# Row maxima taken by half groups of heads, and the attention prologue rearranged, in a four-layer hybrid kernel

## The chip, the cores and the metric

The kernel runs on one core of a Trainium2 chip. The metric is the device time of one execution in microseconds; three executions of the kernel before gave a median of 1833.4 us.

## The reference, cut to what matters

Four layers follow each other on x of 4 x 1024 x 256: attention with 16 heads of 16 columns, a mixture of experts, a state-space layer, and the same mixture of experts again, each behind a layer norm and added to x. Only the attention is touched by the change:

```python
x = jnp.transpose(query, (1, 0, 2)).reshape(sq * b, h)
mixed = x @ Wqkv.T
...
attn = jnp.einsum('gqd,gkd->gqk', q, k) * norm
attn = jax.nn.softmax(attn, axis=-1)
ctx = jnp.einsum('gqk,gkd->gqd', attn, v)
...
out = ctx @ Wproj.T + bproj
```

Each of the 64 pairs of batch and head is a softmax over 1024 keys for 1024 queries.

## The kernel before

The attention works on 16 *quads* (4 batches x 4 quads of 4 heads), numbered q. A quad is one group of 16 *steps* `ks`: two halves of 512 queries (`ks // 8`), and in each eight tiles of 128 keys (`ks % 8`). In a step TensorE makes four score products (one a head, L1124; keys are the weights, 512 queries move), ScalarE takes their exponentials out of PSUM into PB (L845), and TensorE weighs the values with those of the step before (L1136).

Softmax needs each query's maximum ahead of the exponential. So every quad also has *row scores* (L1111): queries are the weights, 512 keys move, and VectorE takes the maximum along the row (L1614) into one column of MX. A quad has 64 such units: 4 heads x 8 query tiles x 2 halves of the keys. Three PSUM banks (3 to 5) hold row scores, so TensorE can be at most three units ahead of VectorE. When all 64 are taken, `minus_maxima` pairs the halves and negates (L1618), TensorE transposes the result (L1117), `split_maxima` splits it on VectorE into three bfloat16 parts by four operations (L1624 to L1630), and `load_maxima` on SyncE (L451) puts the parts as three more contraction rows under the queries in QS. The score products then have the maximum subtracted already.

Queries and keys stand in *stacks* QS and KS, also in bfloat16 parts: 6 x 16 rows make a product of float32 quality. For each quad `project_qk` makes 128 rows (64 of queries, 64 of keys) of 512 tokens in bank 7 (L1091), ScalarE writes the high part to HML (L826), VectorE the remainder to R (L1603), GpSimd splits R in two (`split`, L622 and L624), and SyncE copies the parts into the stacks by 12 DMAs of 128 KB, a query and a key load in turn (`load_stacks`, L444 and L445). HML is one buffer, so ScalarE's next high part waits until all loads of the last quad have landed.

All that runs in hand-written order, by semaphores. `STEP_ORDER` fixes the order of a step on TensorE, with four row scores between the score products and value products. `max_units_of` says which four: up to step 12 those of the next quad, from step 13 on the first twelve of the one after. `shared_bank_uses` lists the side jobs that use PSUM bank 7, each behind a step: projections for the quad after next ("qk", behind steps 2 and 4), the value projections of the next batch ("v", last quad of a batch), transposes of normalized tokens ("ln", second quad), transposes of the context ("ctx") and of the maxima ("max", behind step 13). Each waits on `misc_free`, which counts the jobs that left the bank. In a batch's first quad VectorE also takes the statistics of the next batch's tokens, in its second it normalizes them.

The *prologue* ahead of the first group does the same for quads 0 and 1 at once: four pairs of tiles are normalized, transposed and copied to XNT, all through bank 7; then come the projections of quad 0, the values (which read XB, a copy of the activations made by a DMA, L436), the projections of quad 1, the 64 units of quad 0, and the first 12 of quad 1.

## Time and profile before

| | us |
|---|---|
| three executions | 1831.46, 1833.40, 1833.43 (median 1833.4) |
| the profiled execution | 1832.13 |
| its span in the profile | 1830.4 |
| TensorE busy | 1730.0 (95%), 8958 matrix instructions |
| VectorE busy | 1261.5 (69%) |
| ScalarE busy | 937.9 (51%) |
| GpSimd busy | 512.4 (28%) |

The attention fills about the first half of the span. Busy shares are averages over stages with different limits; the timeline and windows of a stage tell what limits it. "Idle before" in a row is the time in which the engine stood still ahead of an instruction, with what ended it. Matrix instructions overlap, so TensorE's durations can be longer than the distance of their starts.

### The profile page before, as it was taken

Reading aid. Unit: us, or ns where it says so; the run is one execution under the profiler, and the core shown is the slowest. Engines: PE = TensorE matmul, PEld = TensorE weight load, DVE = VectorE, ACT = ScalarE, POOL = GpSimd, SP = SyncE. Lnnn points to the kernel's source line nnn. Section 1 sums busy time; section 2 is a strip of 40 time slices with the busy share of each in tenths; the row PEclk is TensorE's granted clock in tenths of the full one; section 3 lists DMA queues with packets and bytes.
Section 4 is the critical chain, followed back from the end, with each engine's and each line's share of the span. In section 5 each row is a group of like instructions: output and inputs, shape, how many; then the busy total and the mean of one; then the engine's idle time right before and its main releaser. Section 6 shows DMA issues by size and latency. Waiting matters only on the chain.

```text
span 1830.4 us, 27304 instructions
## 1 busy us (share of the span) xinstructions
PE 1730.0 (95%) x8958; PEld 873.2 (48%) x8959; DVE 1261.5 (69%) x2453; ACT 937.9 (51%) x1848; POOL 512.4 (28%) x602
## 2 busy tenths in 40 slices
PE   4999999999999999999999899997999999989998
PEld 2123333233423333332265599653747464646995
DVE  2888888988788988889155533576676776764334
ACT  1057766777667776677833233245373636323331
POOL 2411110211111001110311566210616060634661
PEclk9589999999999999999999999998999999999999
DMA  5232223233212322220212322410000000043226
GB/s 108 35 59 29 43 24 59 36 40 54 36 35 25 59 36 36 35 36 1 93 64 98 107 90 91 136 47 29 1 30 1 14 14 23 0 161 104 93 89 198
DMA packets 63192, 103.80 MB, mean 57 GB/s; under 512 B 10737, under 2 KB 39538, under 8 KB 62834
## 3 DMA queue, kind: packets, MB, share of 16 engines
q1 hardware_dynamic: 53682, 80.24, 20.4%
q0 software_dynamic: 7680, 20.98, 3.7%
q10 hardware_dynamic: 1728, 1.27, 0.2%
q8 instruction: 58, 0.95, 0.2%
q14 instruction: 44, 0.36, 0.1%
HBM read 44.39 MB, written 23.07 MB: 37 GB/s over the span
## 4 chain that ended last, share of the span: by engine, by line
PE 76%; POOL 7%; DVE 6%; issue 5%; ACT 3%; DMA 1%; SPq 0%; DVEq 0%; POOLq 0%; ACTq 0%
PE ps L1136 14%; PE ps L1111 13%; PE ps L1124 12%; PE ps L1361 4%; PE ps L1091 3%; PE ps L1453 3%; PE ps L1313 3%; PE ps L1267 3%; PE ps L1443 3%; PE ps L1272 3%; DVE MX L1614 2%; PE ps L1371 2%; POOL experts_y L708 2%; POOL XR L703 2%; POOL G L752 1%
## 5 line engine op out<-in xcount | busy, mean ns | idle before, releaser
L845 ACT ACTIVATE PB<-ps 128x512 f32<-128x512 f32 x1024 | 544.3, 600 | 257.2 <-PE ps L1124 256.1
L1614 DVE TENSOR_REDUCE MX<-ps 128x1 f32<-128x512 f32 x1024 | 637.7, 681 | 34.2 <-PE ps L1111 29.1
L1111 PE MATMUL ps<-KS,QS 96*128 96x512 bf16 x1024 | 408.8, 401 | 1.8 <-DVE MX L1614 1.4
L1124 PE MATMUL ps<-QS,KS 99*128 99x512 bf16 x1024 | 346.0, 381 | 4.3 <-ACT PB L845 4.1
L1136 PE MATMUL ps<-PB,VQ 128*32 128x512 f32 x2048 | 275.7, 605 | 0.2
L1111 PEld LDWEIGHTS ps<-KS,QS 96*128 96x128 bf16 x1024 | 100.0, 98 | 327.8 <-DVE MX L1614 271.9
L1124 PEld LDWEIGHTS ps<-QS,KS 99*128 99x128 bf16 x1024 | 99.1, 98 | 133.4 <-ACT PB L845 67.6
L1361 PE MATMUL ps<-XRT,WT 128*128 128x128 f32 x1280 | 156.1, 275 | 3.0 <-DVE WT L1877 3.0
L1361 PEld LDWEIGHTS ps<-XRT,WT 128*128 128x128 f32 x1280 | 149.4, 192 | 3.5 <-issue 1.9
L622 POOL TENSOR_TENSOR HML<-R,zeros 128x512 bf16<-128x512 f32 x32 | 40.8, 1274 | 344.9 <-DVE R L1603 344.9
L630 POOL TENSOR_TENSOR VQ<-VS,zeros 128x512 f32<-128x512 f32 x16 | 20.3, 1270 | 308.3 <-PE ps L1136 254.2
L703 POOL DMA_INDIRECT XR<-experts_x,IDX x80 | 81.2, 1015 | 80.8 <-PE ps L1352 64.0
L1883 DVE TENSOR_TENSOR HT<-ps,SGR 128x256 f32<-128x256 f32 x80 | 34.0, 425 | 96.1 <-ACT SGR L931 96.1
L708 POOL DMA_INDIRECT experts_y<-YS,IDY x80 | 80.6, 1007 | 36.8 <-issue 20.2
L1136 PEld LDWEIGHTS ps<-PB,VQ 128*32 128x32 f32 x2048 | 40.8, 108 | 98.1 <-ACT PB L845 79.3
L1925 DVE SCALAR_TENSOR_TENSOR XC<-XPRE,taps,XC 128x1024 f32<-128x1024 f32 x60 | 76.0, 1284 | 15.8 <-ACT XC L962 14.3
L1877 DVE COPY WT<-ARENA 128x1024 f32 x80 | 56.6, 708 | 43.2 <-issue 43.1
L931 ACT ACTIVATE SGR<-ps 128x256 f32<-128x256 f32 x80 | 30.7, 384 | 108.6 <-PE ps L1361 108.6
L1371 PE MATMUL ps<-WD,HT 128*128 x320 | 82.5, 380 | 0.3 <-DVE HT L1883 0.3
L999 ACT ACTIVATE XN<-G 128x512 f32<-128x512 f32 x32 | 20.2, 631 | 110.2 <-POOL G L752 110.2
L1453 PE MATMUL ps<-XNT,wci 128*128 (+1 forms) x160 | 71.0, 596 | 4.1 <-ACT XPRE L957 4.1
L1091 PE MATMUL ps<-XNT,wqk 128*128 128x512 f32 x128 | 65.5, 637 | 9.7 <-DVE R L1603 8.2
(244 smaller groups left out, 2425.1 us busy)
## 6 DMA issues: line engine op xcount, KB each, us to landing
QS<-HML SPq DMA_DIRECT2D x96, 128.0 KB, 6.3
KS<-HML SPq DMA_DIRECT2D x96, 128.0 KB, 6.6
ARENA<-in_w_gu SPq DMA_DIRECT2D x16, 512.0 KB, 6.8
experts_x<-XS SPq DMA_DIRECT2D x16, 512.0 KB, 2.9
XS<-experts_y SPq DMA_DIRECT2D x16, 512.0 KB, 5.0
XIN<-in_x SPq DMA_DIRECT2D x16, 256.0 KB, 4.4
XB<-XNT SPq DMA_DIRECT2D x4, 1024.0 KB, 4.8
X<-in_x SPq DMA_DIRECT2D x4, 1024.0 KB, 9.9
```

Of the source, the lines that this page charges most:

```text
L703: pool.indirect_dma_start(XR[:, t % 4, :], None, xs_dram, bass.IndirectOffsetOnAxis(IDX[:, t:t + 1], 0)).then_inc(xr_in[t % 4], 16)
L708: pool.indirect_dma_start(ys_dram, bass.IndirectOffsetOnAxis(IDY[:, y:y + 1], 0), YS[:, y % Y_SLOTS, :], None).then_inc(y_stored[y % Y_SLO ...
L845: act.activation(PB[:, ks % 2, m, :], ps[:, (step * QH + m) % SCORE_BANKS, :], ACT.Exp, scale=float(HD) ** -0.5).then_inc(exp_done, 1)
L1091: mm = pe.matmul(ps[:, 7, :], wqk[:, kt, j, :], XNT[:, kt, ds(b * XCOLS + (PAD + half * HALF), HALF)], start=(kt == 0), stop=(kt == KT - 1))
L1111: pe.matmul(ps[:, ROW_BANK + unit % ROW_BANKS, :], QS[0:ROWS, j, m, qt * P:(qt + 1) * P], KS[0:ROWS, j, m, kh * HALF:(kh + 1) * HALF], sta ...
L1124: pe.matmul(ps[:, n % SCORE_BANKS, :], KS[0:SROWS, j, m, kt * P:(kt + 1) * P], QS[0:SROWS, j, m, half * HALF:(half + 1) * HALF], start=Tru ...
L1136: mm = pe.matmul(ps[32 * m:32 * m + 32, 6, :], VQ[:, j % 2, kt, m, :], PB[:, ks % 2, m, :], start=(kt == 0), stop=(kt == TB - 1))
L1361: mm = pe.matmul(ps[:, 2 + v, m * P:(m + 1) * P], WT[:, v, kt, m * P:(m + 1) * P], XRT[:, v, kt, :], start=(kt == 0), stop=(kt == KT - 1))
L1371: mm = pe.matmul(ps[:, 6 + v, 0:D], HT[:, v, ft, :], WD[:, ds(e, 1), ft, :].rearrange("p a f -> p (a f)"), start=(ft == 0), stop=(ft == FT ...
L1453: mm = pe.matmul(ps[:, k % 2, :], wci[:, kt, CT_ORDER[ct], :], XNT[:, kt, ds(b * XCOLS + (PAD + half * 512), 512)], start=(kt == 0), stop= ...
L1614: dve.tensor_reduce(MX[:, n:n + 1], ps[:, ROW_BANK + (q * MAX_UNITS + n) % ROW_BANKS, :], AX.X, ALU.max).then_inc(max_taken, 1)
L1925: dve.scalar_tensor_tensor(XC[:, tile, :], XPRE[:, ct % 2, k:k + S], taps[:, tile, k:k + 1], XC[:, tile, :], ALU.mult, ALU.add).then_inc(t ...
```

## The change

Maxima are now taken by *half groups* g = 2 q + half: a unit list of 32 (4 heads x 4 query tiles x 2 key halves) instead of 64, and with it a reduction, a transposition, a split and three loads for each half (16 rows instead of 32). A half group's chain stands behind steps 5 and 13 of a quad. The scores of a half wait for its own maxima only, at steps 0 and 8. The first group's prologue has 32 units and then 12 of the second half. QS is laid out by halves, and queries are loaded by halves (18 DMAs a quad instead of 12, the query loads of 64 KB); the second half of the queries has its own semaphore. QS and KS have three slots instead of four.

In the prologue the four transposed pairs go to banks 7, 6, 5 and 4, the first projection stands between pairs 1 and 2, the projections alternate between banks 7 and 6, the value projections between banks 0, 1 and 2, and quad 0 is split on VectorE (`first_split`). The values read XNT; XB and its loads are gone. SyncE loads quad 1's stacks behind the first maxima, VectorE takes quad 1's remainders between the first row maxima, and GpSimd fills the ones rows of KS before its splits. The value projections of later batches stand behind steps 6, 7, 8 and 10 instead of 5 to 8.

The diff, cut to its core:

```diff
+STACKS = 3
...
-MAX_UNITS = QH * TB * 2
+MAX_UNITS = QH * TB
+PAIRED = MAX_UNITS // 2
...
-STEP_UNITS = MAX_UNITS // KS_STEPS
-MAX_STEP = 12
-EARLY_UNITS = STEP_UNITS * (KS_STEPS - 1 - MAX_STEP)
+STEP_UNITS = MAX_UNITS // TB
+MAX_STEP = 4
+EARLY_UNITS = STEP_UNITS * (TB - 1 - MAX_STEP)
...
-def max_units_of(ks, quads_left):
-    if ks <= MAX_STEP:
-        ahead, first = 1, EARLY_UNITS + STEP_UNITS * ks
+def max_units_of(q, ks):
+    g, s = 2 * q + ks // TB, ks % TB
+    if s <= MAX_STEP:
+        ahead, first = g + 1, EARLY_UNITS + STEP_UNITS * s
     else:
-        ahead, first = 2, STEP_UNITS * (ks - MAX_STEP - 1)
-    return [(ahead, n) for n in range(first, first + STEP_UNITS)] if ahead <= quads_left else []
-def quads_left(j, last):
-    return NQ - 1 - j if last else NQ
+        ahead, first = g + 2, STEP_UNITS * (s - MAX_STEP - 1)
+    return [(ahead, n) for n in range(first, first + STEP_UNITS)] if ahead < 2 * NQ * NB else []
...
+def maxima_taken(g, n):
+    return g * MAX_UNITS + n + 1
...
-        uses += [(5 + g, "v", g) for g in range(4)]
+        uses += [(at, "v", g) for g, at in enumerate((6, 7, 8, 10))]
...
+    uses.append((MAX_STEP + 1, "max", 0))
     if not (last and j == NQ - 1):
-        uses.append((13, "max", 0))
+        uses.append((TB + MAX_STEP + 1, "max", 1))
...
-        XB = sb("XB", [P, KT, S], stack=att)
...
-        KS = sb("KS", [P, NQ, QH, S], BF16, stack=att)
-        QS = sb("QS", [P, NQ, QH, S], BF16, stack=att)
+        KS = sb("KS", [P, STACKS, QH, S], BF16, stack=att)
+        QS = sb("QS", [P, STACKS, 2, QH, HALF], BF16, stack=att)
...
-            def load_xb(b):
-                sp.dma_start(XB[:, :, :], XNT[:, :, ds(b * XCOLS + PAD, S)]).then_inc(xb_ready, 16)
...
-                sp.wait_ge(split_done, 2 * n)
-                for r in range(PARTS):
-                    rows = slice(HD * r, HD * r + HD)
-                    sp.dma_start(QS[rows, j, :, :].rearrange("d m t -> d (m t)"), HML[0:P // 2, Q_PART[r], :]).then_inc(stack_ready[j], 16)
-                    sp.dma_start(KS[rows, j, :, :].rearrange("d m t -> d (m t)"), HML[P // 2:P, K_PART[r], :]).then_inc(stack_ready[j], 16)
...
+                slot = (n - 1) % STACKS
+                for half in range(2):
+                    sp.wait_ge(split_done, 2 * n - 1 + half)
+                    queries_in = late_queries[j] if half else stack_ready[j]
+                    for r in range(PARTS):
+                        rows = slice(HD * r, HD * r + HD)
+                        if half:
+                            sp.dma_start(KS[rows, slot, :, :].rearrange("d m t -> d (m t)"), HML[P // 2:P, K_PART[r], :]).then_inc(stack_ready[j], 16)
+                    for r in range(PARTS):
+                        rows = slice(HD * r, HD * r + HD)
+                        sp.dma_start(QS[rows, slot, half, :, :].rearrange("d m t -> d (m t)"),
+                                     HML[0:P // 2, Q_PART[r], half * HALF:(half + 1) * HALF]).then_inc(queries_in, 16)
...
             load_x(0)
-            sp.wait_ge(misc_free, PAIRS)
-            load_xb(0)
             load_stacks(0, 1)
+            load_maxima(0)
             load_stacks(1, 2)
-            load_maxima(0, 1)
...
-                    if j == 2 and not last:
-                        sp.wait_ge(v_ready, b * 4 + 4)
-                        sp.wait_ge(misc_free, b * BATCH_USES + (FIRST_USES + LN_USES))
-                        load_xb(b + 1)
+                    load_maxima(2 * (q + j) + 1)
                     if not (last and j >= 2):
                         load_stacks((j + 2) % NQ, q + (j + 3))
                     if not (last and j == NQ - 1):
-                        load_maxima((j + 1) % NQ, q + (j + 2))
+                        load_maxima(2 * (q + j) + 2)
...
-            split(0, 0, PAIRS)
-            split(0, 1, PAIRS + 1)
-            pool.wait_ge(misc_free, PAIRS + 6)
+            def ones_rows(slot):
+                if slot > 0:
+                    pool.wait_ge(ks_ones, slot)
+                pool.memset(KS[ROWS:P, slot, :, :], 1.0).then_inc(ks_ones, 1)
+            pool.wait_ge(ln0_rs, PAIRS)
+            for slot in range(STACKS):
+                ones_rows(slot)
+            pool.wait_ge(ks_ones, STACKS)
+            pool.wait_ge(misc_free, 6)
             values(0, 0)
-            split(1, 0, PAIRS + 6)
-            split(1, 1, PAIRS + 7)
-            pool.wait_ge(split_done, 4)
-            for j in range(NQ):
-                if j > 0:
-                    pool.wait_ge(ks_ones, j)
-                pool.memset(KS[ROWS:P, j, :, :], 1.0).then_inc(ks_ones, 1)
-            pool.wait_ge(ks_ones, NQ)
+            split(1, 0, 6)
+            split(1, 1, 7)
...
-            for n in range(2):
-                for half in range(2):
-                    act.wait_ge(qk_ready, 2 * n + half + 1)
-                    high_part(0, DMAS if n else None, half)
+            for k in range(PAIRS):
+                act.wait_ge(tr0_ready, 2 * k + 4)
+                act.activation(XNT[:, :, PAD + 2 * k * P:PAD + (2 * k + 2) * P], ps[:, 7 - k, :].rearrange("p (k c) -> p k c", k=KT),
+                               ACT.Copy).then_inc(tr0_out, 1)
+                if k == PAIRS // 2 - 1:
+                    act.wait_ge(qk_ready, 1)
+                    high_part(0, None, 0, 7)
+            act.wait_ge(qk_ready, 2)
+            high_part(0, None, 1, 6)
+            for half in range(2):
+                act.wait_ge(qk_ready, 3 + half)
+                high_part(0, DMAS, half, 7 - half)
...
+            def project_v(b, g, use, bank=7):
                 shared_bank(use)
-                pe.wait_ge(xb_ready, 16 * (b + 1))
...
-                        mm = pe.matmul(ps[:, 7, s * D:(s + 1) * D], XB[:, kt, t * P:(t + 1) * P], wv[:, kt, :],
+                        mm = pe.matmul(ps[:, bank, s * D:(s + 1) * D], XNT[:, kt, b * XCOLS + PAD + t * P:b * XCOLS + PAD + (t + 1) * P], wv[:, kt, :],
...
+                    pe.wait_ge(max_taken, maxima_taken(g, n - ROW_BANKS))
...
             for k in range(PAIRS):
-                first_transposes(0, k, k)
-            pe.wait_ge(w_att, 32)
+                if k == PAIRS // 2:
+                    pe.wait_ge(w_att, 32)
+                    pe.wait_ge(tr0_out, PAIRS // 2)
+                    project_qk(0, 0, 0, 0, 7)
+                for u in range(2):
+                    pe.wait_ge(xn0_ready, 2 * k + u + 1)
+                    for kt in range(KT):
+                        mm = pe.transpose(ps[:, 7 - k, (2 * kt + u) * P:(2 * kt + u + 1) * P],
+                                          XN0[:, u, kt * P:(kt + 1) * P], ident[:, :])
+                    mm.then_inc(tr0_ready, 1)
+            pe.wait_ge(tr0_out, PAIRS)
+            project_qk(0, 0, 1, 0, 6)
+            for g in range(4):
+                project_v(0, g, 3 if g == 3 else 0, g % 3)
             for half in range(2):
-                project_qk(0, 0, half, PAIRS + half)
-            for g in range(4):
-                project_v(0, g, PAIRS + 2 + g)
-            for half in range(2):
-                project_qk(0, 1, half, PAIRS + 6 + half)
+                project_qk(0, 1, half, 1 + half, 7 - half)
             pe.wait_ge(stack_ready[0], 16 * STACK_DMAS)
             for n in range(MAX_UNITS):
-                row_scores(0, 0, n)
-            transpose_maxima(1, PAIRS + 8)
-            pe.wait_ge(stack_ready[1], 16 * STACK_DMAS)
+                row_scores(0, n)
+            pe.wait_ge(late_queries[0], 16 * PARTS)
+            transpose_maxima(0, 8)
             for n in range(EARLY_UNITS):
-                row_scores(1, 1, n)
-            pe.wait_ge(ks_ones, NQ)
+                row_scores(1, n)
+            pe.wait_ge(ks_ones, STACKS)
...
-                    pe.wait_ge(nm_loaded[j], 48 * (b + 1))
...
+                        if ks % TB == 0:
+                            pe.wait_ge(nm_loaded[j], 48 * (2 * b + ks // TB + 1))
                         step = q * KS_STEPS + ks
-                        units = max_units_of(ks, quads_left(j, last))
+                        units = max_units_of(q, ks)
                         if units and ks == MAX_STEP + 1:
-                            pe.wait_ge(stack_ready[(j + 2) % NQ], 16 * STACK_DMAS * (b + ((j + 2) // NQ + 1)))
+                            pe.wait_ge(stack_ready[(j + 1) % NQ], 16 * STACK_DMAS * (b + ((j + 1) // NQ + 1)))
+                            pe.wait_ge(late_queries[(j + 1) % NQ], 16 * PARTS * (b + ((j + 1) // NQ + 1)))
...
-                        transpose_maxima(q + 2, base + n)
+                        transpose_maxima(2 * q + 1 + arg, base + n)
...
+            def first_split(half):
+                cols = slice(half * HALF, half * HALF + HALF)
+                dve.wait_ge(misc_free, half + 1)
+                dve.tensor_copy(HML[:, 1, cols], R[:, :]).then_inc(mid_done, 1)
+                dve.wait_ge(mid_done, half + 1)
+                dve.tensor_tensor(HML[:, 2, cols], R[:, :], HML[:, 1, cols], ALU.subtract).then_inc(split_done, 1)
...
-            remainder(0, 0)
-            remainder(0, 1)
+            for half in range(2):
+                remainder(0, half, 7 - half)
+                first_split(half)
             for g in range(4):
-                values_out(0, g)
-            remainder(1, 0)
-            remainder(1, 1)
+                values_out(0, g, g % 3)
             for n in range(MAX_UNITS):
                 row_max(0, n)
+                if n in (4, 8):
+                    remainder(1, n // 4 - 1, 8 - n // 4)
             minus_maxima(0)
-            split_maxima(0, PAIRS + 8)
+            split_maxima(0, 8)
...
+                        if ks < KS_STEPS:
+                            for g, n in max_units_of(q, ks):
+                                row_max(g, n)
+                            if ks % TB == MAX_STEP and 2 * q + ks // TB + 1 < 2 * NQ * NB:
+                                minus_maxima(2 * q + ks // TB + 1)```

TensorE in the prologue, the whole of it up to the first attention scores. `XN` are normalized tokens, `wqk` and `wv` projection weights; L1084, L1091, L1101, L1111 and L1117 before are L1172, L1105, L1114, L1125 and L1131 now. Before:

```order
L1084 MATMUL ps<-ident,XN 128x128 x16
L1091 MATMUL ps<-XNT,wqk 128x512 x4
L1101 MATMUL ps<-wv,XB 128x256 x16
L1091 MATMUL ps<-XNT,wqk 128x512 x4
L1111 MATMUL ps<-KS,QS 128x512 x64
L1117 MATMUL ps<-ident,NM 32x128
L1111 MATMUL ps<-KS,QS 128x512 x13
```

And now:

```order
L1172 MATMUL ps<-ident,XN 128x128 x8
L1105 MATMUL ps<-XNT,wqk 128x512 x2
L1172 MATMUL ps<-ident,XN 128x128 x8
L1105 MATMUL ps<-XNT,wqk 128x512 x2
L1114 MATMUL ps<-wv,XNT 128x256 x16
L1105 MATMUL ps<-XNT,wqk 128x512 x4
L1125 MATMUL ps<-KS,QS 128x512 x32
L1131 MATMUL ps<-ident,NM 16x128
L1125 MATMUL ps<-KS,QS 128x512 x13
```

One projection of quad 0 moved between the transposes, and half of the row scores moved behind the first attention scores.

SyncE in the prologue, from the first loads of x on (`XIN` is x, `HML` holds the split projections, `NMS` the split maxima); the second pair of rows of before stands six times for a quad. Before:

```order
L432 DMA XIN<-in_x 128x2x256 x4
L436 DMA XB<-XNT 128x2x1024 [waits misc_free]
L444 DMA QS<-HML 16x4x1024 [waits split_done]
L445 DMA KS<-HML 16x4x1024
L444 DMA QS<-HML 16x4x1024
```

And now, down to quad 1's first loads:

```order
L437 DMA XIN<-in_x 128x2x256 x4
L453 DMA QS<-HML 16x4x512 [waits split_done]
L453 DMA QS<-HML 16x4x512 x5
L449 DMA KS<-HML 16x4x1024 [waits split_done]
L449 DMA KS<-HML 16x4x1024 x5
L453 DMA QS<-HML 16x4x512 x6
L461 DMA QS<-NMS 1x16x128 [waits nm_hi]
L461 DMA QS<-NMS 1x16x128 [waits nm_mid]
L461 DMA QS<-NMS 1x16x128 [waits nm_split]
L453 DMA QS<-HML 16x4x512 [waits split_done]
L453 DMA QS<-HML 16x4x512 x5
```

The key loads moved into one run of six behind the first half's queries, and quad 1's loads moved behind the maxima's.

VectorE in the first group, from step 4's row maxima (`x8` before: steps 3 and 4) to step 6. `ST` are layer norm statistics, `R` the remainder of a projection, `MX`, `NM`, `NR` and `NMS` the maxima on their way. Before:

```order
L1614 TENSOR_REDUCE MX<-ps 128x1 [waits max_scored] x8
L1575 BN_STATS ST<-XIN 128x6 [waits x_in0]
L1575 BN_STATS ST<-XIN 128x6
L1603 TENSOR_TENSOR R<-ps,HML 128x512 [waits split_done,hi_done]
L1614 TENSOR_REDUCE MX<-ps 128x1 [waits max_scored,ln0_stat]
L1614 TENSOR_REDUCE MX<-ps 128x1 [waits max_scored] x3
L1579 BN_AGGR MV<-ST 128x2 x2
L1614 TENSOR_REDUCE MX<-ps 128x1 [waits max_scored] x4
L1575 BN_STATS ST<-XIN 128x6 [waits x_in1]
```

And now:

```order
L1648 TENSOR_REDUCE MX<-ps 128x1 [waits max_scored] x8
L1652 TENSOR_REDUCE NM<-MX 128x16 [waits max_taken]
L1600 BN_STATS ST<-XIN 128x6 [waits x_in0,nm_red]
L1600 BN_STATS ST<-XIN 128x6
L1628 TENSOR_TENSOR R<-ps,HML 128x512 [waits split_done,hi_done]
L1648 TENSOR_REDUCE MX<-ps 128x1 [waits max_scored,ln0_stat]
L1648 TENSOR_REDUCE MX<-ps 128x1 [waits max_scored] x3
L1604 BN_AGGR MV<-ST 128x2 x2
L1658 CAST NMS<-ps 16x128 [waits nmT_ready]
L1660 TENSOR_TENSOR NR<-ps,NMS 16x128 [waits nm_hi]
L1662 CAST NMS<-NR 16x128 [waits misc_free]
L1664 TENSOR_TENSOR NMS<-NR,NMS 16x128 [waits nm_mid]
```

The reduction of the maxima moved in ahead of the statistics, and the four operations that split them behind step 5's row maxima, where the next row maxima stood before.

## Rows read from the trace of the kernel before

**Rows 1.** Windows of two stretches: us, busy (x count), PEclk, DMA.

```profile
60.00:90.00 30.00, 29.04 (x49) 5.03 (x48) 30.00 (x51) 0.00 (x0) 10.87 (x8) 0.50 0.31 33
120.00:800.00 680.00, 677.63 (x3674) 226.25 (x3673) 583.95 (x1054) 468.90 (x891) 91.02 (x101) 1.00 0.28 39
```

**Rows 2.** Timeline of the prologue: start, us, engine, line, operation [idle before <-releaser].

```profile
10.81 0.60 ACT L817 ACTIVATE XNT<-ps 128x512 f32<-128x512 f32 x1
...
11.47 1.11 PE L1084 MATMUL ps<-ident,XN 128*128 128x128 f32 x4 [2.03 <-ACT XNT L817]
...
16.97 3.75 PE L1091 MATMUL ps<-XNT,wqk 128*128 128x512 f32 x4 [0.78 <-ACT XNT L817]
...
22.13 3.38 PE L1091 MATMUL ps<-XNT,wqk 128*128 128x512 f32 x4 [1.41 <-DVE R L1603]
...
26.92 1.99 PE L1101 MATMUL ps<-wv,XB 128*128 128x256 f32 x8 [1.41 <-DVE R L1603]
...
29.47 0.64 SPq L444 DMA_DIRECT2D QS<-HML  x1
...
38.03 1.99 PE L1091 MATMUL ps<-XNT,wqk 128*128 128x512 f32 x4 [0.78 <-DVE VS L1610]
...
45.39 0.60 ACT L826 ACTIVATE HML<-ps 128x512 bf16<-128x512 f32 x1 [19.24 <-DMA KS<-HML]
...
50.34 1.49 PE L1111 MATMUL ps<-KS,QS 96*128 96x512 bf16 x3
...
51.82 38.35 DVE L1614 TENSOR_REDUCE MX<-ps 128x1 f32<-128x512 f32 x64
...
54.53 14.20 POOL L644 MEMSET KS<- 32x4096 bf16 x4
```

**Rows 3.** Landings: key stack loads (L445), 20 to 60 us; maxima loads in the loop.

```profile
DMA to landing us min/median/max: 3.9/6.0/8.7
...
QS<-NMS SPq DMA_DIRECT2D x42, 8.0 KB, 1.9
```

**Rows 4.** Timeline: the first group's maxima, split and loaded, and the first score.

```profile
91.28 1.85 SPq L451 DMA_DIRECT2D QS<-NMS  x3
...
91.85 0.28 DVE L1630 TENSOR_TENSOR NMS<-NR,NMS 32x128 bf16<-32x128 f32 x1
...
98.64 1.06 PE L1124 MATMUL ps<-QS,KS 99*128 99x512 bf16 x2
```

**Rows 5.** Timeline: the maxima behind step 13, row scores of steps 14 and 16, TensorE.

```profile
828.21 0.27 PE L1117 MATMUL ps<-ident,NM 128*32 128x128 f32 x1
828.33 0.38 PE L1111 MATMUL ps<-KS,QS 96*128 96x512 bf16 x1
...
830.72 0.39 PE L1111 MATMUL ps<-KS,QS 96*128 96x512 bf16 x1
...
834.16 0.38 PE L1111 MATMUL ps<-KS,QS 96*128 96x512 bf16 x1
```

**Rows 6.** Timeline: step 5 behind a projection; then a layer norm group's.

```profile
802.14 0.38 PE L1111 MATMUL ps<-KS,QS 96*128 96x512 bf16 x1
...
802.97 0.69 DVE L1603 TENSOR_TENSOR R<-ps,HML 128x512 f32<-128x512 f32 x1 [1.87 <-ACT HML L826]
...
803.58 6.76 DVE L1614 TENSOR_REDUCE MX<-ps 128x1 f32<-128x512 f32 x11
...
594.68 0.75 DVE L1586 TENSOR_SCALAR XN<-XIN,MV,RS 128x256 f32<-128x256 f32 x2
```

**Rows 7.** Windows, the scores alone (L1124): six steps with row scores, six without.

```profile
841.15:858.20 17.05, 8.13 (x24) 2.26 (x24) 1.00 0.00 0
887.40:901.80 14.40, 7.26 (x24) 1.84 (x24) 1.00 0.27 86
```

**Rows 8.** Timeline: the bias added to X, and the first use of it.

```profile
883.43 18.01 POOL L681 TENSOR_TENSOR X<-X,bias_row 128x2048 f32<-128x2048 f32 x4 [45.42 <-DMA X<-in_x]
...
925.24 0.69 DVE L1723 TENSOR_TENSOR X<-ps,X 128x512 f32<-128x512 f32 x1 [1.99 <-PE ps L1223]
```

More of the change, by code:

```diff
@@ L163, in shared_bank_uses @@
     return sorted(uses, key=lambda use: use[0])
-FIRST_USES = PAIRS + 9
-LN_USES = sum(len(shared_bank_uses(j, False)) for j in range(2)) - 1
+FIRST_USES = 9
 BATCH_USES = sum(len(shared_bank_uses(j, False)) for j in range(NQ))
@@ L1659, in batch @@
                     q = b * NQ + j
-                    ahead = not (last and j == NQ - 1)
                     for ks in range(KS_STEPS + 1):
```

104 lines of the change are left out of this document (53 added, 51 removed).

## The prediction

> **What bounds the kernel now.** I read the windows first, to see where TensorE is the limit. From 120 to 800 us it is busy 677.63 of 680 us at the full granted clock, so in the attention loop every added TensorE instruction or wait is paid in full. From 60 to 90 us VectorE is busy all 30 us and the granted clock is 0.50, the lower of its two levels (1.2 GHz): there VectorE sets the pace [rows 1]. Then the timeline of the prologue, to see who waits for whom. TensorE and ScalarE take turns on one PSUM bank, so the first projection starts at 16.97; the split of the first quad ends on GpSimd and SyncE issues its stack loads from 29.47; ScalarE waits 19.24 us for the last of them, to 45.39; only then can the second quad be projected, and the row scores start at 50.34, after which 64 row maxima take 38.35 us on VectorE [rows 2]. The first attention score comes at 98.64 [rows 4]. The change works on this prologue and pays in the loop, so the sum has these two sides.
>
> **The change, part by part.**
>
> *Row scores start earlier.* With a bank for each pair of tiles, the second pair's transposes need not wait for the first copy (the 2.03 us of idle in the row at 11.47 go [rows 2]). ScalarE copies pair 0 from 10.81 to 11.41 and pair 1 behind it, to 12.0, and the first projection can run from 12.1: 3.75 us, to 15.9. Then the two left pairs of transposes at 1.11 us, to 18.1, ScalarE's copy at 0.60, and the second projection from 18.8. It took 3.38 at 22.13 and 1.99 at 38.03; I take 2.7, to 21.5. ScalarE's high part 0.60 and VectorE's remainder 0.69 [rows 6] bring 22.8. The split is now a cast and a subtraction on VectorE: the subtraction at the same 0.69, the cast between 0.28, as for an operation of 128 columns [rows 4], and 0.69, taken as 0.5: 24.0, against 29.47 before. Of the stack loads six key DMAs must land before the row scores; issued every 0.6 us, the last starts at 27.2. Such loads landed after 3.9 to 8.7 us [rows 3]; with fewer of them ahead I take 5: 32.2. TensorE meanwhile has four value projections and both of the next quad at 1.99 each: six times 1.99 from 21.5 is 33.5, which ends later. So row scores start at 33.5 and not 50.34: **16.8 us less**, between 14 (all loads at 8.7) and 19 (second projection at 1.99, no gaps).
>
> The trace shows VectorE's row maxima at an unchanged 0.60 while GpSimd's four memsets of KS run beside them [rows 2], but those read PSUM. The Trainium skill, "SBUF — State Buffer", section "SBUF: two separate sides", says that VectorE and GpSimd share one port pair and that an operation that takes it locks the other out until its end; VectorE's cast between two SBUF tiles may be such an operation. The three memsets left, 3.55 us each (14.20 over four), are moved ahead of the splits, to where the first casts fall. By that rule a cast would end up to 3.55 us later, the stack loads with it; they have 1.3 us of slack against TensorE, so the row scores would start up to 2.3 later and the whole would come to 1817.9. No row here shows such a wait; the sum goes by the row.
>
> *Half the row maxima.* 32 rather than 64 maxima stand ahead of the first group: 32 x 0.60 = 19.2 us less. The 12 early units behind them stay. New in that stream are the two remainders of the second quad, 2 x 0.69, which stood ahead of it before (the first maximum then came 1.48 us after the first row score, now about 0.8: 0.7 gained). The first of them waits for the late half of the queries: issued to 31.1, landed at 35 to 40, plus 0.60 on ScalarE; VectorE gets there at 37.3, so 0 to 3 us of wait; I take 0.6. Together **17.9 us less** (15.5 to 18.5). The first score then comes 34.7 us earlier, at about 64.
>
> *The second quad's stacks go later.* SyncE now issues them behind the three maxima loads, 18 DMAs at about 0.64, from 5.5 us ahead of the first score (91.28 + 1.85 = 93.13 against 98.64 [rows 4]) to 6 us behind it. ScalarE's next high part, at the end of step 2, waits for their last landing, 3.9 to 8.7 us behind the last issue: about 9.5 to 14.5 after the first score. Three steps of 2.84 [rows 7] and a projection of 1.99 bring TensorE there after 10.5, more at the lower clock. I take 0 and keep 0 to 4.
>
> *Sixteen more chains of maxima in the loop.* A chain at step 13 stretches the transposition and two steps of 2.84 to 834.16 - 828.21 = 5.95: 0.27 in all, 0.12 of it the transposition [rows 5]. That is the price where VectorE has caught up. The new chains stand at step 5, behind the second remainder. There VectorE starts at 803.58 with a backlog that it works off without a break for 11 maxima, 6.76 us [rows 6]. Four casts and subtractions at up to 0.28 [rows 4] put about 1.1 us into that backlog, behind the fourth maximum. The fifth would then end at 807.8, and the score that needs its bank is due at 802.14 + 2.84 + 0.12 + 2.39 (the fourth row score's place in a step, 830.72 - 828.33 [rows 5]) = 807.5. So TensorE waits 0.3, and the next ones some 0.3 more: with the transposition 0.8 a chain. In groups with layer norm on VectorE (a normalization of 0.75 stands in the same stretch [rows 6]) there is no slack left to eat: 1.1. In groups with value projections VectorE idles for them: 0.6. In the last two groups nothing is projected: 0.27. The sum is 6 x 1.1 + 3 x 0.8 + 3 x 0.6 + (0.8 + 0.8 + 2 x 0.27) = **12.9 us more**; ends are 16 x 0.27 = 4 and 16 x 1.5 (the chain, a reduction at no more than 0.28 and the transposition, all uncovered) = 24.
>
> *The same work at the end.* The 32 row scores taken from the prologue now fill the last three steps of the second last group and five of the last. A step with them takes 17.05 / 6 = 2.84, one without 14.40 / 6 = 2.40 [rows 7]: 8 x 0.44 = 3.5, and I add 0.5 for the context transposition and the chain of maxima that hid behind ScalarE in these steps: **4.0 us more**.
>
> *At nothing:* the dropped copy of the activations (its load was hidden behind some 30 us), value projections that read XNT (same shapes on TensorE), the smaller slots. The loads of X now queue behind maxima that come eight steps, some 20 us, later. The bias work that follows them, 18.01 us in four batches, started at 883.43; the first batch is used at 925.24 and the others after it [rows 8], so a start at about 903 still ends in cover. Without that cover what is late of the 18 would be paid.
>
> **Sum:** -16.8 - 17.9 + 0 + 12.9 + 4.0 = -17.8 us. The profiled execution took 1832.13; 1814.3 by its own clock. The median of the runs is 1.3 above it, so 1815.6.
>
> **Rivals.**
> *Chains that cost next to nothing.* If VectorE absorbs the new chains as it does those of step 13, they cost 4 and not 12.9: 1806.7. For it: 1.87 us of idle stand just ahead of the remainder. Against: the chain falls behind that idle time, into a run without any [rows 6].
> *A prologue at the lower clock.* Granted clock and durations go apart early on: the projection at 16.97 took twice that at 38.03. If TensorE stays at 1.2 GHz through the value projections, these take 4 x 3.98 and the second quad's 2 x 3.75 from 22.2: row scores start at 45.6, 12.1 us later than taken: 1827.7. Against: before, the pace had doubled by the value projection at 26.92, and TensorE is now given its work closer together.
> *Slower: the maxima land too late.* Each half group waits at its first step until three small loads are in. The chain ends about 807.2, the last load starts at about 807.5 and lands 1.9 later [rows 3], and step 8 begins at 802.14 + 3 x 2.84 + 0.8 = 811.5: a margin of 2.1. If these loads had to queue behind stack loads and landed as those do, after 6.0, the 16 half groups would wait 2.0 us each: 32 more, 1847.6. It turns the gain into a loss from a landing of 5.1 us on (17.8 / 16 = 1.1 of wait each). Against: SyncE is given them ahead of the 18 stack loads of the same group, and the ones before have landed by then.
> *The loop eats the gain.* The same sum breaks even where a new chain costs 0.8 + 17.8 / 16 = 1.9 us, above the 1.5 that its whole work comes to; so this needs a wait that I do not see.
>
> **How the numbers follow.** The forecast's mechanism has 0.74, the cheap chains 0.10, the slow prologue 0.08, the late maxima 0.05, and 0.03 is left for what I do not see. Within the forecast the ends of the terms (14 to 19, 15.5 to 18.5, 0 to 4, 4 to 24) do not all fall on one side; two thirds of each way give 1804 to 1827, which takes in the cheap chains and leaves out most of the slow prologue and the late maxima: 8 in 10. A measurement of this kernel tells some 0.2%, 3.7 us, from no change. Slower by more than that is the late maxima, 0.05; within it lie the upper ends and part of the slow prologue's spread, 0.06; faster 0.89.
>
> **What would show it.** Right: first row score near 33 us and first attention score near 64; 32 maxima in one run ahead of it; in the loop steps of 3 us and more behind step 5, shortest in the last batch; about 13 us more of loop up to the last group; no wait on the maxima's loads. Wrong: a first attention score after 70; TensorE idle at steps 0 or 8 of a group; value projections of 4 us in the prologue; ScalarE waiting on query loads in step 2 for more than 4 us; new chains that cost under 0.3 or over 1.5 us each.

## The result and the profile after

The changed kernel takes **1817.2 us** (median of 4 runs, 1817.0 to 1818.7) against 1833.4 for the kernel before: a ratio of 0.9914, 95% interval 0.9902 to 0.9926. The forecast was 1815.6. The profiled execution took 1816.96, its span 1815.2. So the total is near the forecast, but one step of the sum missed by 6 us, and smaller misses the other way made up for most of it.

The windows first, the same two kinds of stretch as in [rows 1]:

```profile
60.00:70.00 10.00, 7.89 (x16) 1.70 (x17) 9.28 (x19) 0.00 (x0) 0.00 (x0) 0.50 0.17 59
120.00:800.00 680.00, 671.72 (x3625) 225.10 (x3625) 585.34 (x1084) 462.88 (x877) 87.95 (x89) 1.00 0.20 34
```

The stretch at clock 0.50 under VectorE's maxima is still there, though it ends sooner, and the attention loop still belongs to TensorE: 671.72 of 680 us busy, 5.9 us less than before.

The timeline of the changed kernel's prologue and first group answers to [rows 2, 4]:

```profile
12.04 3.75 PE L1105 MATMUL ps<-XNT,wqk 128*128 128x512 f32 x4 [1.08 <-ACT XNT L837]
12.58 10.67 POOL L643 MEMSET KS<- 32x4096 bf16 x3
...
16.33 7.07 DVE L1611 TENSOR_SCALAR XN<-XIN,MV,RS 128x256 f32<-128x256 f32 x2 [4.63 <-PE ps L1172]
...
19.85 0.44 PE L1172 MATMUL ps<-ident,XN 128*128 128x128 f32 x2 [3.21 <-DVE XN L1611]
...
23.45 0.69 PE L1172 MATMUL ps<-ident,XN 128*128 128x128 f32 x2 [3.16 <-DVE XN L1611]
24.03 0.43 DVE L1635 CAST HML<-R 128x512 bf16<-128x512 f32 x1
...
24.83 3.78 PE L1105 MATMUL ps<-XNT,wqk 128*128 128x512 f32 x4 [0.69 <-ACT XNT L837]
28.40 8.12 PE L1114 MATMUL ps<-wv,XNT 128*128 128x256 f32 x32
...
39.85 0.82 PE L1125 MATMUL ps<-KS,QS 96*128 96x512 bf16 x3
...
47.24 13.83 DVE L1648 TENSOR_REDUCE MX<-ps 128x1 f32<-128x512 f32 x23
...
62.18 1.84 SPq L461 DMA_DIRECT2D QS<-NMS  x3
...
69.54 1.06 PE L1139 MATMUL ps<-QS,KS 99*128 99x512 bf16 x2
```

Read it from the second row. The three memsets of KS run on GpSimd from 12.58 to 23.25. VectorE reaches the last pair's two normalizations at 16.33 and is done with them 7.07 us later; such a pair takes 0.75 in [rows 6]. TensorE's transposes of that pair come one at a time, at 19.85 and 23.45, each behind more than 3 us of idle time, and the second projection starts at 24.83, not at the forecast's 18.8. It then runs at 3.78, not at 1.99. The cast, which was the one feared, takes 0.43. The row scores start at 39.85 (33.5 was forecast, 50.34 before), and the first attention score at 69.54 (64 forecast, 98.64 before).

One of the chains of maxima that are new in the loop, at step 5 of quad 1 (layer norm on VectorE), answers to [rows 5, 6]:

```profile
140.90 0.69 DVE L1628 TENSOR_TENSOR R<-ps,HML 128x512 f32<-128x512 f32 x1 [1.71 <-ACT HML L832]
...
141.51 2.47 DVE L1648 TENSOR_REDUCE MX<-ps 128x1 f32<-128x512 f32 x4
...
142.86 0.27 PE L1131 MATMUL ps<-ident,NM 128*16 128x128 f32 x1
...
143.90 0.75 DVE L1611 TENSOR_SCALAR XN<-XIN,MV,RS 128x256 f32<-128x256 f32 x2
...
144.57 0.27 DVE L1658 CAST NMS<-ps 16x128 bf16<-16x128 f32 x1
...
144.88 0.28 DVE L1660 TENSOR_TENSOR NR<-ps,NMS 16x128 f32<-16x128 f32 x1
145.20 0.22 DVE L1662 CAST NMS<-NR 16x128 bf16<-16x128 f32 x1
145.45 0.28 DVE L1664 TENSOR_TENSOR NMS<-NR,NMS 16x128 bf16<-16x128 f32 x1
145.66 1.87 DVE L1648 TENSOR_REDUCE MX<-ps 128x1 f32<-128x512 f32 x3
146.38 0.39 PE L1125 MATMUL ps<-KS,QS 96*128 96x512 bf16 x1 [0.95 <-DVE MX L1648]
```

It is the backlog that the prediction described: remainder, four maxima, the normalization, the four small instructions (145.66 - 144.57 = 1.09 us), and only then the fifth maximum, for whose bank TensorE waits 0.95 us. With the transposition's 0.12 that is the price of this chain. What TensorE pays in all is read from the distance of one quad's step-13 transposition to the next quad's, before and after. It grew by 1.08 and 1.09 in quads with layer norm, by 0.66 in a plain one, by 0.46 with value projections, and by 0.67, 0.68 and 0.71 in the last batch. The 0.71 is not a chain alone: in the second last quad the kernel before has no row scores any more behind step 12, and one more step with them costs 0.44 [rows 7]. The chain there is worth 0.26: steps 5 to 7 take 8.79 us in place of 8.53. From the first score to the last step-13 transposition (fifteen of the sixteen new chains) the loop takes 787.93 us in place of 775.75: 12.2 more, of which 11.7 are the chains.

### The profile page after: what moved, and what is told of

Same layout as the page of the kernel before. It is cut to its first block, busy times and chain, and to the rows that moved or that the text cites. A ratio compares the mean times of both kernels' runs of the same rounds, so it can differ in the third digit from the quotient of the medians.

```text
span 1815.2 us, 27571 instructions
## 1 busy us (share of the span) xinstructions
PE 1715.2 (94%) x8974; PEld 873.8 (48%) x8975; DVE 1287.9 (71%) x2537; ACT 940.6 (52%) x1848; POOL 504.9 (28%) x597
## 3 DMA queue, kind: packets, MB, share of 16 engines
q10 hardware_dynamic: 1728, 1.27, 0.2%
## 4 chain that ended last, share of the span: by engine, by line
PE 73%; DVE 9%; POOL 7%; issue 6%; ACT 3%; DMA 1%; DVEq 0%; POOLq 0%; SPq 0%; ACTq 0%
PE ps L1125 13%; PE ps L1151 13%; PE ps L1139 11%; PE ps L1386 4%; PE ps L1105 3%; PE ps L1478 3%; PE ps L1468 3%; PE ps L1338 3%; DVE MX L1648 3%; PE ps L1292 2%; PE ps L1297 2%; PE ps L1396 2%; POOL experts_y L716 2%; POOL XR L711 2%; PE ps L1114 2%
## 5 line engine op out<-in xcount | busy, mean ns | idle before, releaser
L1648 DVE TENSOR_REDUCE MX<-ps 128x1 f32<-128x512 f32 x1024 | 639.0, 680 | 35.2 <-PE ps L1125 29.8
L1125 PE MATMUL ps<-KS,QS 96*128 96x512 bf16 x1024 | 400.4, 392 | 10.3 <-DVE MX L1648 9.7
L1139 PE MATMUL ps<-QS,KS 99*128 99x512 bf16 x1024 | 347.4, 381 | 2.5 <-ACT PB L859 2.3
L1125 PEld LDWEIGHTS ps<-KS,QS 96*128 96x128 bf16 x1024 | 99.4, 97 | 337.8 <-DVE MX L1648 279.9
L1139 PEld LDWEIGHTS ps<-QS,KS 99*128 99x128 bf16 x1024 | 99.7, 98 | 118.2 <-ACT PB L859 52.4
L637 POOL TENSOR_TENSOR VQ<-VS,zeros 128x512 f32<-128x512 f32 x16 | 20.3, 1269 | 319.4 <-PE ps L1151 240.1
L1338 PE MATMUL ps<-wsd,HS 128*128 128x256 f32 x256 | 59.4, 387 | 8.0 <-DVE X L1894 8.0
```

Source lines behind the costliest of these rows:

```text
L1125: pe.matmul(ps[:, ROW_BANK + unit % ROW_BANKS, :], QS[0:ROWS, q % STACKS, half, m, qt * P:(qt + 1) * P], KS[0:ROWS, q % STACKS, m, kh * HA ...
L1139: pe.matmul(ps[:, n % SCORE_BANKS, :], KS[0:SROWS, slot, m, kt * P:(kt + 1) * P], QS[0:SROWS, slot, half, m, :], start=True, stop=True).th ...
L1338: mm = pe.matmul(ps[:, 4 + k, s * D:(s + 1) * D], HS[:, t % 2, ft, tok], wsd[:, ft, :], start=(ft == 0), stop=(ft == FT - 1))
L1648: dve.tensor_reduce(MX[:, n:n + 1], ps[:, ROW_BANK + unit % ROW_BANKS, :], AX.X, ALU.max).then_inc(max_taken, 1)
```

## The experiments

Three theories were on trial. **The lock**: a GpSimd memset and certain VectorE operations exclude each other for a whole instruction, and this alone delayed the row scores. **Separate sums**: what is saved in the prologue reaches the end in full, and each added chain costs the loop what it adds to VectorE's backlog, that is to the work VectorE still has to do there. **The rivals**: that something else held the normalizations, that the chain's price lies in TensorE's transposition, or that the one queue of loads takes the prologue's gain back. All ratios are to the kernel before.

### Memsets moved back

```diff
-            pool.wait_ge(ln0_rs, PAIRS)
-            for slot in range(STACKS):
-                ones_rows(slot)
-            pool.wait_ge(ks_ones, STACKS)
             pool.wait_ge(misc_free, 6)
             values(0, 0)
             split(1, 0, 6)
             split(1, 1, 7)
+            pool.wait_ge(split_done, 4)
+            for slot in range(STACKS):
+                ones_rows(slot)
```

> The changed kernel with its four... in fact three memsets of the stacks' rows of ones moved back behind the split of quad 1 on GpSimd, where the kernel before had them. Lock theory (a GpSimd memset and VectorE's normalization of SBUF to SBUF exclude each other, so that each of pair 3's two normalizations waited out one memset of 3.55 us): the two normalizations take about 0.7 us together in place of 7.07, the transposes of pair 3 follow at once, the row scores start near 34 in place of 39.85, and the whole is 5 to 6.5 us shorter, about 1811. Rival (the normalizations were late for another reason, e.g. their inputs or the clock at the start): row scores still near 40 and the time within 1.5 us of the changed kernel's. Second rival (the memsets must fall somewhere, and beside the maxima they hold VectorE up instead): the row scores start near 34, the 64-row-score stage is longer by several us, and the whole is within 1.5 us of the changed kernel's.

Measured: 1809.0 us, ratio 0.9875 (0.9858 to 0.9893), 8.2 below the changed kernel. The timeline of this run:

```profile
16.21 0.77 DVE L1610 TENSOR_SCALAR XN<-XIN,MV,RS 128x256 f32<-128x256 f32 x2 [4.64 <-PE ps L1171]
...
18.48 1.99 PE L1104 MATMUL ps<-XNT,wqk 128*128 128x512 f32 x4 [0.69 <-ACT XNT L836]
...
20.31 7.07 PE L1113 MATMUL ps<-wv,XNT 128*128 128x256 f32 x32
...
31.75 0.82 PE L1124 MATMUL ps<-KS,QS 96*128 96x512 bf16 x3 [0.94 <-DMA KS<-HML]
...
41.54 11.44 DVE L1647 TENSOR_REDUCE MX<-ps 128x1 f32<-128x512 f32 x19
41.86 10.63 POOL L643 MEMSET KS<- 32x4096 bf16 x3
...
53.70 1.26 POOL L637 TENSOR_TENSOR VQ<-VS,zeros 128x512 f32<-128x512 f32 x1
...
54.40 0.64 DVE L1661 CAST NMS<-NR 16x128 bf16<-16x128 f32 x1
...
61.85 1.06 PE L1138 MATMUL ps<-QS,KS 99*128 99x512 bf16 x2
```

The normalizations are back at 0.77 and the row scores start 8.1 us earlier, more than the 6 expected. The rest is TensorE's clock, as these windows of the changed kernel and then of this run show (24 to 31 us, granted clock third from the end):

```profile
24.00:31.00 7.00, 6.31 (x13) 3.62 (x13) 2.78 (x5) 1.20 (x2) 0.00 (x0) 0.53 0.16 56
```

```profile
24.00:31.00 7.00, 6.81 (x24) 4.15 (x22) 2.04 (x3) 0.00 (x0) 1.26 (x1) 1.00 0.99 134
```

After two idle stretches of over 3 us the changed kernel's TensorE runs its next work mostly at the lower level, 1.2 GHz. That made the second projection 1.8 us and the value projections 1.05 us longer; 0.94 of it is taken back, as in this run TensorE waits that long for the last key load. Moved back, the memsets run beside 19 maxima at 0.60 each: these read PSUM and are not delayed. Both rivals fall. Behind them a cast from SBUF to SBUF takes 0.64 in place of 0.21 while GpSimd copies values, a small case of the same kind.

### Memsets in pieces, where the change has them

```diff
-                pool.memset(KS[ROWS:P, slot, :, :], 1.0).then_inc(ks_ones, 1)
+                for m in range(QH):
+                    for part in range(2):
+                        last = pool.memset(KS[ROWS:P, slot, m, part * HALF:(part + 1) * HALF], 1.0)
+                last.then_inc(ks_ones, 1)
```

> The changed kernel with each of the three memsets cut into 8 pieces of 512 columns, at the same place in GpSimd's program. Lock theory with the lock held for one instruction: a normalization waits for one piece (about 0.45 us) and not for a whole memset, so pair 3's two take about 1 to 1.7 us together in place of 7.07, the row scores start near 34.5, and the whole is about 5 us shorter. Rival (the two share a bandwidth and slow each other for as long as the memsets last): the normalizations still take 5 to 7 us together and the time stays within 1.5 us of the changed kernel's.

Measured: 1809.9 us, ratio 0.9868 (0.9853 to 0.9883). Its timeline:

```profile
12.40 12.32 POOL L645 MEMSET KS<- 32x512 bf16 x24
...
16.17 1.36 DVE L1614 TENSOR_SCALAR XN<-XIN,MV,RS 128x256 f32<-128x256 f32 x2 [4.64 <-PE ps L1175]
...
18.15 0.59 DVE L1638 CAST HML<-R 128x512 bf16<-128x512 f32 x1
...
18.77 0.69 DVE L1640 TENSOR_TENSOR HML<-R,HML 128x512 bf16<-128x512 f32 x1
...
22.09 0.78 DVE L1638 CAST HML<-R 128x512 bf16<-128x512 f32 x1
...
32.30 0.82 PE L1128 MATMUL ps<-KS,QS 96*128 96x512 bf16 x3 [1.27 <-DMA KS<-HML]
```

GpSimd writes the same bytes over the same stretch, and the normalizations take 1.36, not 7.07. So it is not a shared bandwidth: VectorE waits for the instruction that is running, and short instructions make short waits. The casts wait too, 0.16 and 0.35 above their 0.43. The subtraction of two SBUF tiles at 18.77 does not: 0.69 as always, with memsets on both sides of it. The Trainium skill, "SBUF — State Buffer", section "SBUF: two separate sides", says just this: whichever starts first holds the shared port pair for the whole instruction, and an operation with two SBUF inputs conflicts only with a GpSimd operation that reads SBUF, which a memset does not. The trace agrees, with 0.69 for the one and 3.5 per memset for the other.

### High part of the maxima alone

```diff
-SROWS = ROWS + 3
+SROWS = ROWS + 1
...
-                for r, part_ready in enumerate((nm_hi, nm_mid, nm_split)):
+                for r, part_ready in enumerate((nm_hi,)):
...
-                            pe.wait_ge(nm_loaded[j], 48 * (2 * b + ks // TB + 1))
+                            pe.wait_ge(nm_loaded[j], 16 * (2 * b + ks // TB + 1))
...
-                dve.tensor_tensor(NR[:, :], ps[0:PAIRED, 7, 0:P], NMS[:, 0, :], ALU.subtract).then_inc(misc_free, 1)
-                dve.wait_ge(misc_free, use + 1)
-                dve.tensor_copy(NMS[:, 1, :], NR[:, :]).then_inc(nm_mid, 1)
-                dve.wait_ge(nm_mid, g + 1)
-                dve.tensor_tensor(NMS[:, 2, :], NR[:, :], NMS[:, 1, :], ALU.subtract).then_inc(nm_split, 1)
+                dve.sem_inc(misc_free, 1)
```

> The changed kernel that loads the row maxima's high bf16 part alone: the remainder, its cast and its remainder (three VectorE instructions of each half's chain) and two of the three row loads are left out, and the score matmul has two rows of ones less. Every score of a row is then shifted by the rounded maximum, numerators and denominator alike. My account (each of the sixteen added chains delays TensorE at step 5 by the VectorE time that it puts in, 0.46 to 1.09 us, and the old sixteen sit inside cover or cost as much): the step at which the copy of maxima runs loses about 0.35 to 0.6 us at each of 32 places less what was covered, the time from the first score on is 5 to 10 us shorter, about 1808 to 1812. Rival (the cost of a second chain is the transposition on TensorE and the wait for the bank, which stay): within 2 us of the changed kernel's time.

Measured: 1804.3 us, ratio 0.9847 (0.9831 to 0.9863), 12.9 below the changed kernel, a little more than expected. From the first transposition of maxima to the last the loop takes 807.24 us in place of 819.07: 0.38 less in the mean of 31. The three instructions are 0.78 of VectorE's time (145.66 - 144.88 above), but the mean hides two different prices. The transpositions at steps 5 and 13 of quad 2, a plain one, in the changed kernel and then in this run:

```profile
195.84 0.27 PE L1131 MATMUL ps<-ident,NM 128*16 128x128 f32 x1
...
219.74 0.27 PE L1131 MATMUL ps<-ident,NM 128*16 128x128 f32 x1
```

```profile
189.85 0.27 PE L1131 MATMUL ps<-ident,NM 128*16 128x128 f32 x1
...
213.14 0.27 PE L1131 MATMUL ps<-ident,NM 128*16 128x128 f32 x1
```

The stretch behind the step-5 chain went from 23.90 us to 23.29: 0.61 of the 0.78 had reached TensorE. In quads with layer norm it is 0.64 to 0.68, with value projections 0.34, and in the second last quad, where nothing is projected, 0.15. Behind the step-13 chains it is 0.14 to 0.16 everywhere. So a new chain, which stands in VectorE's backlog, passes most of its VectorE time on, and an old one little. The rival, which would have left the time alone, falls: a plain quad now takes 50.07 us, against 50.16 in the kernel before. In quads with layer norm two short chains still cost 0.27 more than one full chain did before; how that rest divides between the transposition, the first cast and the reduction was not taken apart.

In the profiled execution, at 1801.9 us the fastest of the five, the prologue was 3 us shorter for a reason not in the edit:

```profile
12.35 10.84 POOL L643 MEMSET KS<- 32x4096 bf16 x3
...
15.73 4.01 DVE L1611 TENSOR_SCALAR XN<-XIN,MV,RS 128x256 f32<-128x256 f32 x2 [4.25 <-PE ps L1172]
...
20.38 3.10 DVE L1635 CAST HML<-R 128x512 bf16<-128x512 f32 x1
23.51 0.69 DVE L1637 TENSOR_TENSOR HML<-R,HML 128x512 bf16<-128x512 f32 x1
...
36.88 0.82 PE L1125 MATMUL ps<-KS,QS 96*128 96x512 bf16 x3 [1.32 <-DMA KS<-HML]
```

VectorE came to the normalizations at 15.73, some 0.6 us sooner, while the first memset was still running. Now one normalization and the first cast each wait out a memset (3.10 for a cast of 0.43). So the prediction's fear for the cast comes true as well; which instruction is caught depends on tenths of a microsecond.

### Both

The two edits above together:

```diff
-SROWS = ROWS + 3
+SROWS = ROWS + 1
...
-            pool.wait_ge(ln0_rs, PAIRS)
-            for slot in range(STACKS):
-                ones_rows(slot)
...
+            pool.wait_ge(split_done, 4)
+            for slot in range(STACKS):
+                ones_rows(slot)
```

> Both edits together: the memsets behind quad 1's split and the high part of the maxima alone (the other two parts are left out as in the run with the high part alone). If the two costs are separate, as I hold, their gains add up: about 6 from the prologue and 5 to 10 from the loop, 1802 to 1806. Rival (one of the two was cover for the other, or the prologue's gain is taken back by the first maxima): the sum is at least 2 us short of the two gains.

Measured: **1797.1 us**, ratio 0.9801 (0.9787 to 0.9814): faster than both kernels, 20.1 us below the changed one. The two gains were 8.2 and 12.9, together 21.1; the 1.0 that is missing lies within the spread of the run with the high part alone (1801.9 to 1810.5 us), at least one execution of which had some 3 us of the prologue's by the luck of the lock. With the memsets moved back in both versions that luck plays no part: the maxima's edit then takes the time from 1809.0 to 1797.1, and the loop from the first transposition to the last from 818.56 to 807.66. So the runs show no loss between the two.

### The prologue alone, whole quads

The kernel before with the spread prologue and the first split on VectorE; the constants, the stacks and the maxima remain as before (the diff, cut, is against the kernel before):

```diff
-            split(0, 0, PAIRS)
-            split(0, 1, PAIRS + 1)
+            for half in range(2):
+                remainder(0, half, 7 - half)
+                first_split(half)
...
-                project_v(0, g, PAIRS + 2 + g)
+                project_v(0, g, 3 if g == 3 else 0, g % 3)
...
-                project_qk(0, 1, half, PAIRS + 6 + half)
+                project_qk(0, 1, half, 1 + half, 7 - half)
```

> The kernel before with the spread prologue alone: idle banks, V from the transposed X, first split on VectorE, and the memsets where they were before; the maxima stay in whole quads with sixty-four in the prologue, four stack slots and one load of maxima a quad. My account: the row scores start at about 32, as in the changed kernel with the memsets moved back (31.8), which is 18.6 earlier than before (50.34), and all of it is kept, since the same 64 maxima and loads follow: first score near 80, the whole about 1815. The half groups are then worth the difference to the changed kernel with the memsets moved back (1809.0): about minus 6, that is 18 off the prologue and some 12 to 16 given back. Rival (a head start of the row scores is lost again to the one queue that issues loads, since the second quad's stacks and the maxima then fall together): first score later than 84 and the whole above 1819.

Measured: 1820.4 us, ratio 0.9930 (0.9917 to 0.9944), short of what I expected by 5 us. Its timeline, and then SyncE's in the run with the memsets moved back:

```profile
23.03 0.70 SPq L439 DMA_DIRECT2D QS<-HML  x1
...
30.19 0.61 SPq L440 DMA_DIRECT2D KS<-HML  x1
38.98 4.39 PE L1102 MATMUL ps<-KS,QS 96*128 96x512 bf16 x8 [8.19 <-DMA KS<-HML]
...
79.86 0.39 PE L1108 MATMUL ps<-ident,NM 128*32 128x128 f32 x1 [1.44 <-DVE NM L1625]
...
88.03 1.06 PE L1115 MATMUL ps<-QS,KS 99*128 99x512 bf16 x2
```

```profile
18.80 3.87 SPq L453 DMA_DIRECT2D QS<-HML  x6
23.04 3.76 SPq L449 DMA_DIRECT2D KS<-HML  x6
26.85 3.79 SPq L453 DMA_DIRECT2D QS<-HML  x6
```

The number is the rival's, the cause is not. Nothing collides behind the row scores: from them to the first score it is 88.03 - 38.98 = 49.05, where it was 48.30 before. They start 7.2 us late, because stacks loaded by whole quads cannot be issued before the second half's split, at 23.03, and with a query and a key load in turn the last key load goes out at 30.19. Loaded by halves, six query loads are out of the queue by 22.7 and the keys by 26.8. So the loads by halves are a part of the gain that the expectation for this run left out; the prediction had them in its last key load at 27.2. With the memsets at the same place, the half groups and their loads together are worth 11.4 us (1820.4 against 1809.0), not 6. The loop agrees with the kernel before: 784.03 us from the first transposition of maxima to the last, 783.91 there.

### Two smaller ones

Quad 1's stacks issued ahead of the first maxima again:

```diff
-            load_maxima(0)
             load_stacks(1, 2)
+            load_maxima(0)
```

> The changed kernel with one thing undone: SyncE issues the stacks of quad 1 ahead of the first maxima, as the kernel before did, and not behind them. My account of that step was nothing, since quad 1's stacks are not read before step 8 of quad 0 and the maxima wait for their 32 row scores anyway: first score within 0.5 us of 69.5 and the time within 1.5 us of the changed kernel's 1817.2. Rival (the issue of the stacks delays the maxima, or the late stacks held something up in the changed kernel): the first score 3 us later, or the whole over 1.5 us shorter.

Measured: 1816.8 us, ratio 0.9909 (0.9894 to 0.9924), the first score at 69.3: nothing, as the prediction priced it.

The maxima's step moved from 5 to 6, in the changed kernel and in the best one:

```diff
-MAX_STEP = 4
+MAX_STEP = 5
```

> The changed kernel with the last row scores of a half group one step later (the transposition of the maxima at step 6 of each half in place of 5), so that 8 units in place of 12 are done ahead of the first score. Theory A (the first score waits for those units on TensorE and VectorE, not for the maxima's landing): the first score comes about 2.4 us earlier after the first transposition (from 8.15 to about 5.8), and the loop pays 0.44 for the added step with row scores once, so the whole is about 2 us shorter, 1815. Theory B (a chain's cost depends on what else VectorE has at that step: at step 5 it follows the query and key job of step 4; at step 6 it would not): the chains of every kind become cheaper, 0.2 to 0.6 each, and the whole is 5 us or more shorter. Rival (the maxima, loaded a step later, land too late for step 8): a wait on the maxima's load at each of 32 places and the whole longer by 5 us or more.

Measured: 1841.2 us, ratio 1.0042 (1.0029 to 1.0056), 24 slower than the changed kernel. Theory A held (the first score at 67.0, 2.5 earlier), and was buried by the rival. The waits of TensorE in this run:

```profile
PE ps L1125 <- DMA QS<-NMS: 18.9, 24, 0.9
```

At 24 of the half groups TensorE waits about 0.8 us for the maxima's load, 18.9 of the 24 us; the changed kernel's list has no such row. Theory B could not be seen under it.

> The version with the memsets behind quad 1's split and the maxima's high part alone (the middle and low parts are left out, so that all scores of a row are shifted alike), with the maxima's step moved to 6 as well. If the first score waits for the early units, about 2 us less than 1797.1; with theory B as much more as the run with that edit alone shows; no change or more if the load of maxima then ends last.

Measured: 1802.5 us, ratio 0.9841 (0.9828 to 0.9855), 5.4 above the same version at step 5: the first score is 2.6 earlier (58.02 against 60.66), but from the first transposition to the last the loop takes 816.44 us in place of 807.66. With one load in place of three the maxima's load is hardly to blame. TensorE waits only 1.2 us for it in the whole loop. But at step 6 the transposition of the maxima meets other users of bank 7: it waits 2.6 us for copies of value projections and 2.5 for copies of normalized tokens. Together that is 6.3 of the 8.8 us; the rest was not traced. Plain quads late in the loop, free of these waits, take 50.11 us against 50.06: theory B is not borne out for the short chain.

## Why the prediction was right and where it was wrong

- *Row scores at 33.5: wrong, by 6.35 us.* The step that failed is the one that lets "the two left pairs of transposes" follow the first projection at once and puts the second projection at 18.8. It took VectorE's normalization of the last pair as free. The prediction had the memsets there and the rule on the shared ports, but asked only whether the cast "may be such an operation", and gave the rule a price but no chance of its own; the normalization, also one SBUF tile to another, stood in the same stretch with no slack at all. Against the run with the memsets moved back it cost 8.1, not the 2.3 worked out for a cast with 1.3 of slack: the second projection starts 6.35 later, and it and the value projections take 2.8 longer at TensorE's lower clock behind the two idle stretches, less the 0.94 that TensorE waits for key loads without the lock. Without the lock the row scores start at 31.75, earlier than my 33.5: the second projection takes 1.99 and not 2.7, and the four value projections and two projections behind it take 10.5 and not six times 1.99. That the whole came out 0.7 us from the 1817.9 given for the rule is chance.
- *Half the maxima, 17.9: right, 18.6.* The first score came 29.10 earlier, 10.49 of it by the row scores.
- *Second quad's stacks later, 0: right,* shown by undoing it.
- *Sixteen more chains, 12.9: right in size and by kind.* Fifteen of them cost 11.7, where 12.6 were taken; 1.1, 0.8, 0.6 and 0.27 were taken by kind, 1.08, 0.67, 0.46 and 0.26 measured. That it comes from VectorE's instructions is shown for most of it: leaving three of them out takes back some 0.6 of the 0.67 in a plain quad, 0.34 of the 0.46 with value projections, and 0.64 to 0.68 of the 1.08 with layer norm, where some 0.4 stay open.
- *The end, 4.0: right, 3.6* (from the last step-13 transposition of maxima to the last context copy 49.07 in place of 45.47), and 4.0 with the 0.44 of the one step with row scores ahead of it.
- *Not foreseen:* the rest of the program, behind the last copy, is 1.9 us shorter (908.66 in place of 910.54). No edit touches that part, and in the ten profiles it takes between 905.6 and 911.1, so 1.9 cannot be told from their spread.
- *The late maxima as a rival:* the margin I gave was 2.1 us. One step later (2.84) the load is late by 0.8, as the margin says. It was the nearest danger.
- *The other rivals:* chains that cost next to nothing (4 us) fall with the 12.2. The prologue at the lower clock came in part, and for another reason: behind the two waits the second projection took 3.78, and the row scores started between the 33.5 of the forecast and the 45.6 of that rival. The first score at 69.54 missed the prediction's sign of being wrong, a first score after 70, by 0.46.

The sum on the profiled execution, with 12.2 for the loop and 3.6 for the end: 1814.3 + 6.35 - 0.7 - 0.7 - 0.4 - 1.9 = 1816.95, against 1816.96.

## What to carry to other kernels

Before moving a GpSimd memset or copy, list every VectorE cast or normalization from one SBUF tile to another that can fall beside it, and price each of them on the critical path at a whole GpSimd instruction, plus what TensorE's clock loses in the wait; or cut the memset in pieces. A load cut so that its first half can be issued before the second half is ready, with the keys in one run, let the row scores start 7.2 us earlier here. Work added to VectorE was passed on to the bound TensorE mostly where VectorE ran behind (0.61 of 0.78 in a plain quad) and little where it had caught up (0.15). Read it from the distance between equal places of two rounds, one kind of place at a time: a mean over both (0.38) shows neither.

## What the runs showed of the hardware

- Each memset of 32x4096 (3.5 us) held back a normalization of 128x256 (7.07 for two in place of 0.77) or a cast of 128x512 (3.10 in place of 0.43); cut into 24, the same bytes cost 1.36 for the two normalizations and 0.59 and 0.78 for the casts. Maxima and remainders that read PSUM, and a subtraction of two SBUF tiles, were not held.
- Behind idle stretches of 3.21 and 3.16 us TensorE's granted clock was 0.53 over the next 7 us, where it was 1.00 in the run without them; a projection of 1.99 took 3.78. Duration and granted clock do not always go together: the first projection took 3.75 at a granted 1.00.
- The 24 pieces took 12.32 us where three memsets took 10.67. A piece takes 0.52, but up to 0.80 beside VectorE's normalizations and casts, and a whole memset 3.68 in place of 3.51 behind a normalization that began first: GpSimd is held as well.
